# A two-layer graph attention kernel: units of two pairs of heads in three blocks, in place of six steps of one pair

### What is the reference?

```python
h = jnp.maximum(_layernorm(x, axis=-1), 0.0)
x = x + _L0_gnn_ref(h, adj, gamma, beta, w_qkv, w_out, b_out)   # LN, 8 heads
h = jnp.maximum(_layernorm(x, axis=-1), 0.0)
x = x + _L1_gnn_ref(h, adj, Wq, Wk, Wv, Wo, bo)                 # 4 heads
# in each: softmax(where(mask, q k^T / 8, very low)) v, then the output projection
```

### What does the change do?

The three blocks of a turn each handle a unit of two pairs, four heads. In block `b` PE does the attention of the unit in front, the scores of the unit behind (both pairs), and then the transposes of the block's own unit, two heads after the first job and two after the next. Each of four banks serves a head's scores and, once DVE has taken these, the transposes of the same head of the unit before; the attention's bank holds two pairs side by side. DVE writes the masked scores into `probs` and ACT exponentiates them in place. High and low parts of the attention and the reciprocals of the sums go by two pairs and by pairs instead of by pairs and by heads. The normalisation of the second layer's input moves from the start of the next turn to the third block. The orders on ACT, DVE and PE are written out by hand.

```diff
-    EARLY = [[("qk0", 0)], [("turn1", 0), ("out1", 0)], [("qk1", 0)], [("qk0", 3)], [("v0", 0)], [("out0", 0)]]
-    LATE = [[("qk0", 1)], [("qk0", 2)], [("v1", 0)], [("qk1", 1)], [("v0", 1), ("turn0", 0)], []]
+    SECTIONS = [
+        [("turn1", 0), 0, 1, ("out1", 0), 2, 3, ("qk1", 0), ("qk1", 1), ("qk0", 0)],
+        [("v1", 0), 0, 1, ("qk0", 1), 2, 3, ("qk0", 2), ("qk0", 3)],
+        [("out0", 0), 0, 1, ("v0", 0), 2, 3, ("v0", 1), ("turn0", 0)],
+    ]
...
-        scores = [bank("scores_even"), bank("scores_odd")]
-        turned = [bank("turned_even"), bank("turned_odd")]
+        head_bank = [bank(f"head{h}") for h in range(HEADS)]
...
# ACT, block 0 (blocks 1 and 2 alike, with v1 and three qk0, with two v0 and turn0)
+                attended_high(turn, 0)
+                exps(turn, 0, 0)
+                job(turn, "turn1", 0)
+                exps(turn, 0, 1)
+                copy_turned(turn, 0, 0)
+                copy_turned(turn, 0, 1)
+                exps(turn, 0, 2)
+                copy_turned(turn, 0, 2)
+                copy_turned(turn, 0, 3)
+                exps(turn, 0, 3)
+                job(turn, "qk1", 0)
+                job(turn, "qk1", 1)
+                job(turn, "qk0", 0)
...
# DVE, blocks 0 and 2
+                attended_low(turn, 0)
+                take_scores(turn, 0, 0)
+                job(turn, "turn1", 0)
+                take_scores(turn, 0, 1)
+                make_mask1(turn)
+                invert(turn, 0, 0)
+                job(turn, "out1", 0)
+                norm0_x(turn)
+                invert(turn, 0, 1)
+                job(turn, "qk1", 0)
+                job(turn, "qk1", 1)
+                job(turn, "qk0", 0)
...
+                attended_low(turn, 2)
+                take_scores(turn, 2, 0)
+                take_scores(turn, 2, 1)
+                norm0_apply(turn)
+                job(turn, "out0", 0)
+                norm1_moments(turn)
+                invert(turn, 2, 0)
+                invert(turn, 2, 1)
+                norm1_apply(turn)
+                job(turn, "turn0", 0)
+                h0_low(turn)
...
# PE
+            def turn_probs(turn, b, h):
+                half = turn.half(b)
+                pe.wait_ge(probs_written, after(turn, lambda n: heads_through(n, b, h)))
+                pe.wait_ge(least_written, after(turn, lambda n: heads_through(*unit_behind(n, b), h)))
...
             def one_turn(turn):
-                for s in range(STEPS):
-                    if has_step(turn, s):
-                        score(turn, s)
-                    if has_step_before(turn, s):
-                        turn_probs(turn, s)
-                    for j in EARLY[s]:
-                        job(turn, j)
-                    if has_step_before(turn, s):
-                        attend(turn, s)
-                    for j in LATE[s]:
-                        job(turn, j)
+                for b in range(BLOCKS):
+                    attend(turn, b)
+                    score(turn, b, 0)
+                    score(turn, b, 1)
+                    for item in SECTIONS[b]:
+                        if item in range(HEADS):
+                            turn_probs(turn, b, item)
+                        else:
+                            job(turn, item)
```

More of the change, by code:

```diff
@@ L51, in graph_attention @@
     PAIRS1 = INNER1 // PAIR
-    STEPS = PAIRS0 + PAIRS1
+    assert PAIRS0 == 4 and PAIRS1 == 2
+    BLOCKS = 3
+    HEADS = 4
     SCALE = HEAD ** -0.5
@@ L130, in has, with has_unit, has_behind, has_in_front @@
             return exists(self.first + shift)
+        def has_unit(self, b):
+            return unit_exists(self.first, b)
+        def has_behind(self, b):
+            return unit_exists(*unit_behind(self.first, b))
+        def has_in_front(self, b):
+            return unit_exists(*unit_in_front(self.first, b))
+        def half(self, b):
+            return (BLOCKS * self.first + b) % 2
     def after(turn, f):
@@ L325, in graph_attention, with attended_parts @@
         block = ctx.enter_context(nc.Block())
[L327 to L334, removed]
+        def attended_parts(b, layer0, layer1):
+            if b == 0:
+                return layer1[:, :, :].rearrange("p k n -> p (k n)")
+            return layer0[:, 2 * (b - 1):2 * b, :].rearrange("p k n -> p (k n)")
         @block.sync
@@ L376, in _, with normalize @@
                                channel_multiplier=1).then_inc(constants, 1)
[L378 to L383, removed]
+            def normalize(turn, b, pair):
+                half = turn.half(b + 1)
+                pool.wait_ge(inverse_written, after(turn, lambda n: 2 * units_before(*unit_behind(n, b)) + pair + 1))
+                for h in (2 * pair, 2 * pair + 1):
+                    head = probs[:, half, h, :, :]
+                    pool.tensor_tensor(head, head, inverse[:, half, h, :].unsqueeze(2).to_broadcast([P, T, N]),
                                        ALU.mult).then_inc(probs_written, 1)
             def scale1(turn):
-                pool.wait_ge(mid_moments, graphs(turn, -1))
+                pool.wait_ge(mid_moments, graphs(turn, 0))
                 pool.tensor_tensor(eps_term[:, 2, :], moments[:, 2, :, 1], eps_tile[:, :], ALU.add)\
                     .then_inc(eps1_written, 1)
-                pool.wait_ge(eps1_written, graphs(turn, -1))
+                pool.wait_ge(eps1_written, graphs(turn, 0))
                 pool.tensor_tensor(ln_scale[:, 1, :], eps_term[:, 2, :], minus_half[:, :],
@@ L412, in one_turn @@
             def one_turn(turn):
-                for s in range(STEPS):
[L414 to L424, removed]
+                for b in range(BLOCKS):
+                    if b == 0 and turn.has(0):
                         if turn.first == 0:
@@ L433, in one_turn @@
                                            ALU.add).then_inc(residual0_written, 1)
-                    if s == 3 and turn.has(2):
-                        scale0(turn)
-                    if has_step(turn, s):
-                        normalize(turn, s)
+                    if b == 1 and turn.has(-1):
+                        old = past(turn, lambda n: bank_jobs_through(n, ("out1", 0)))
+                        if old is not None:
+                            pool.wait_ge(job_drained[JOBS["out1", 0][0]], old)
+                        pool.wait_ge(job_drained[JOBS["out0", 0][0]], drained(turn, ("out0", 0), later=1))
+                        pool.tensor_tensor(residual1[:, :, :], x_mid[:, :, :], bias1_rows[:, :, :],
+                                           ALU.add).then_inc(residual1_written, 1)
+                    if b == 2 and turn.has(2):
+                        scale0(turn)
+                    if turn.has_behind(b):
+                        normalize(turn, b, 0)
+                    if b == 2 and turn.has(0):
+                        scale1(turn)
+                    if turn.has_behind(b):
+                        normalize(turn, b, 1)
             run(pool, one_turn)
@@ L454, in weights_high, with exps @@
                 act.activation(hi[:, :, queries:], raw[:, :, queries:], ACT.Copy).then_inc(w_high, 1)
[L456 to L462, removed]
+            def exps(turn, b, h):
+                if not turn.has_behind(b):
+                    return
+                half = turn.half(b + 1)
+                act.wait_ge(least_written, after(turn, lambda n: heads_through(*unit_behind(n, b), h)))
@@ L467, in exps @@
                 last.then_inc(exps_written, 1)
[L469 to L483, removed]
@@ L485, in job, with copy_turned, attended_high @@
-            def job(turn, j):
-                name, p = j
+            def copy_turned(turn, b, h):
+                if not turn.has_unit(b):
+                    return
+                act.wait_ge(turned_done, after(turn, lambda n: heads_through(n, b, h)))
+                act.activation(probsT[:, h, :, :], head_bank[h][:, :].rearrange("p (t n) -> p t n", t=T),
+                               ACT.Copy).then_inc(probsT_written, 1)
+            def attended_high(turn, b):
+                if not turn.has_in_front(b):
+                    return
+                act.wait_ge(attended_done, after(turn, lambda n: units_through(*unit_in_front(n, b))))
+                act.activation(attended_parts(b, attn0_hi, attn1_hi), attended[:, :], ACT.Copy).then_inc(attn_high, 1)
@@ L487, in job @@
+            def job(turn, name, p):
+                j = (name, p)
                 b, g_shift = JOBS[j]
-                even = (turn.first + g_shift) % 2
                 if not turn.has(g_shift):
@@ L512, in job, with split_here @@
                                    ACT.Copy).then_inc(job_drained[b], 1)
+            def split_here(turn, b):
+                if (turn.first, b) in SPLIT_AT:
+                    weights_high(SPLIT_AT[turn.first, b])
             def one_turn(turn):
@@ L526, in one_turn @@
                     act.dma_start(adj1[:, :, :], turn.rows(adj_d, -1)).then_inc(adj1_loaded, 16)
```

(218 more changed lines are left out.)

126 lines of the change are left out of this document (42 added, 84 removed), and 6 rows, old and new, of the table JOBS.

### Where does the old version spend its time?

One profiled execution on the slowest core, in us unless ns is written; L12 is line 12 of the kernel. 1 busy time (PEld: TensorE's weight loads), 2 busy tenths in 40 slices (PEclk: granted clock), 3 DMA queues, 4 the chain that ended last, 5 costly groups with the idle time before them and its releaser, 6 DMA issues.

```text
span 1245.3 us, 31812 instructions
## 1 busy us (share of the span) xinstructions
PE 1183.9 (95%) x9856; PEld 974.2 (78%) x9856; DVE 854.0 (69%) x3463; ACT 848.7 (68%) x2472; POOL 548.9 (44%) x650
## 2 busy tenths in 40 slices
PE   4899999999999999999999999999999999999986
PEld 3678887887878878787887878878788787888864
DVE  5677776676767677676776767677676776776553
ACT  2677776676767677676676767767676776777673
POOL 1344544444444444444444444444344444445452
PEclk9999999999999999999999999999999999999997
DMA  4001100101000101010001001001001011000000
GB/s 154 25 18 31 32 23 14 30 26 30 22 24 19 30 26 30 22 27 16 28 28 30 21 16 28 28 28 30 22 13 30 26 30 31 21 13 23 20 10 19
DMA packets 45809, 34.00 MB, mean 27 GB/s; under 512 B 19344, under 2 KB 44688, under 8 KB 45712
## 3 DMA queue, kind: packets, MB, share of 16 engines
q1 hardware_dynamic: 27728, 28.32, 7.5%
q10 hardware_dynamic: 17984, 4.72, 1.6%
HBM read 24.64 MB, written 8.39 MB: 27 GB/s over the span
## 4 chain that ended last, share of the span: by engine, by line
PE 84%; issue 6%; POOL 4%; DVE 3%; ACT 2%; DMA 0%; DVEq 0%; POOLq 0%; ACTq 0%
PE jobs L827 42%; PE attended L818 14%; PE scores_even L777 10%; PE turned_even L792 7%; PE turned_odd L792 7%; POOL probs L383 3%; PE jobs L900 2%; PE scores_odd L777 2%; DVE stats L609 1%; ACT probs L464 1%; POOL ln_scale L392 1%; ACT attn_hi L483 0%; DVE moments L614 0%; DMA x_in<-in_x 0%; DVE masked L580 0%
## 5 line engine op out<-in xcount | busy, mean ns | idle before, releaser
L383 POOL TENSOR_TENSOR probs<-probs,inverse 128x512 f32<-128x512 f32 x384 | 399.2, 1040 | 573.9 <-DVE inverse L596 572.6
L464 ACT ACTIVATE probs<-masked,least 128x256 f32<-128x256 f32 x768 | 382.5, 503 | 55.4 <-DVE least L580 53.4
L818 PE MATMUL attended<-probsT,values 128*64 128x256 f32 x1536 | 209.9, 394 | 6.7 <-ACT probsT L474 6.7
L474 ACT ACTIVATE probsT<-turned_even 128x512 f32<-128x512 f32 x192 | 114.3, 595 | 140.5 <-PE turned_even L792 140.5
L596 DVE RECIPROCAL inverse<-sums 128x2 f32<-128x2 f32 x384 | 62.4, 163 | 154.4 <-ACT probs L464 154.4
L580 DVE CUSTOM_DVE_ANT_0 masked<-scores_even,mask 128x256 f32<-128x256 f32 x384 | 146.7, 419 | 31.3 <-issue 31.3
L827 PE MATMUL jobs<-h0T_hi,weights_hi 128*128 128x256 f32 x512 | 156.6, 306 | 7.8 <-DVE weights_lo L555 6.1
L464 ACT ACTIVATION_READ_ACCUMULATOR probs<-masked,least 128x1 f32 x768 | 147.9, 193 | 0.0
L818 PEld LDWEIGHTS attended<-probsT,values 128*64 128x64 f32 x1536 | 94.5, 137 | 68.1 <-issue 21.0
L580 DVE CUSTOM_DVE_ANT_0 masked<-scores_odd,mask 128x256 f32<-128x256 f32 x384 | 146.5, 419 | 0.0
L827 PE MATMUL jobs<-h0T_hi,weights_lo 128*128 128x256 f32 x512 | 145.0, 283 | 0.0
(11 more groups left out here) (86 smaller groups left out, 3345.3 us busy)
## 6 DMA issues: line engine op xcount, KB each, us to landing
x_in<-in_x SPq DMA_DIRECT2D x32, 256.0 KB, 2.8
x_again<-in_x SPq DMA_DIRECT2D x32, 256.0 KB, 2.7
out_x<-y SPq DMA_DIRECT2D x32, 256.0 KB, 2.2
adj<-in_adj ACTq DMA_DIRECT2D x64, 64.0 KB, 2.0
weights<-in_w SPq DMA_DIRECT2D x1, 1024.0 KB, 6.0
weights<-in_w SPq DMA_DIRECT2D x1, 768.0 KB, 10.6
weights<-in_w SPq DMA_DIRECT2D x1, 512.0 KB, 8.2
bias_rows<-in_bias ACTq DMA_DIRECT2D x2, 256.0 KB, 7.0
```

The costliest lines, as they stand in the source:

```text
L383: pool.tensor_tensor(pair, pair, inverse[:, s % 2, head, :].unsqueeze(2).to_broadcast([P, T, N]), ALU.mult).then_inc(probs_written, 1)
L464: last = act.activation(probs[:, s % 2, head, t, :], masked[:, s % 2, head, t, :], ACT.Exp, bias=least[:, s % 2, head, t:t + 1], scale=-1. ...
L474: act.activation(probsT[:, k, head, :, :], turned[head][:, :].rearrange("p (t n) -> p t n", t=T), ACT.Copy).then_inc(probsT_written, 1)
L818: last = pe.matmul(attended[HEAD * head:HEAD * (head + 1), 0:N], v, probsT[:, k, head, t, :], start=(t == 0), stop=(t == T - 1))
```

### What were the times without the change?

| what | before |
|---|---|
| median of 3 runs (lowest to highest) | 1246.59 us (1246.41 to 1246.89) |
| profiled execution: its time, its span | 1246.99 us, 1245.3 us |
| granted clock of TensorE | 0.992 |
| busy: PE, PEld | 1183.9 us (95%), 974.2 us (78%) |
| busy: DVE, ACT, POOL | 854.0 us (69%), 848.7 us (68%), 548.9 us (44%) |
| chain that ended last | PE 84%, issue 6%, POOL 4%, DVE 3%, ACT 2% |
| in it, by line | jobs L827 42%, attended L818 14%, scores_even L777 10%, turned_even and turned_odd L792 7% each |
| PE waiting for POOL's probs, over the span | 14.5 us (turned_even), 12.5 us (turned_odd) |
| PE busy in the first 40 us, in the last 66 us | 21.04 us, 50.64 us |
| copy of a transposed head (ACT L474), mean | 595 ns and 593 ns |

### What happened to the run time?

New time over old: 1.0042, so close to no change.

Against the kernel before on the same chip the changed kernel takes 1250.15 us (median of 8 runs, 1249.75 to 1254.03) where the one before takes 1245.97 us (8 runs): a ratio of 1.0042, 95% interval 1.003 to 1.0053. It is slower by about 4 us. The profiled execution has a span of 1250.5 us and took 1252.22 us.

The account below looks back on a forecast made before the run. TensorE was taken to bound mid-run; 1.3 to 1.8 us of switches and 0.8 of POOL waits saved, about 1.5 lost in new waits, net 0.6 to 1.1 us over 32 turns: 1246.6 - 25, about 1222 us, range 1178 to 1262.

Parts of the forecast that it names:

- Fewer changes of kind of work: On TensorE, grouping scores and attention in three blocks instead of six steps was to save 1.3 to 1.8 us a turn.
- entering them twice in a block: Transposes entered twice per block, counted within the 0.8 to 0.95 us of switches in each of three blocks.
- The waits for POOL's probabilities: Most of 27 us of waits for POOL's probabilities was to go, as a unit has a whole block: 0.8 us a turn.
- The shared banks: In block 0 transposes wait until DVE has taken the new scores: 1 to 2 us a turn, about 1.5.
- the start, assumed unchanged: Fill and drain, before and after the middle of the run, were to take as long as before.
- The strongest way to the other side: Block 0's takes, copies and exponentials hold TensorE 3 us a turn, ending near 1265 us; chance of slower 0.23.
- The late start: Part of the slower case: block 0's lateness is handed from block to block, the time ending near 1265 us.

### Why was the prediction wrong?

A time of 1222 us was forecast, faster with a chance of 0.70; the kernel took 1250.15 us, slower by 0.42% and within the range given (1178 to 1262). The main cause: the change does make TensorE's turn shorter, by about 3.4 us, and gives all of it back in waits of about 3.4 us a turn in block 0, which come from the order of the work on DVE, ACT and POOL. With that order changed in three places, and units, banks and matmuls as they were, the kernel took 1169.72 us, 6.1% less than the kernel before.

- "Fewer changes of kind of work save 1.3 to 1.8 us a turn": right in kind, too small. By the pieces of the trace a turn without waits takes 34.1 us (11.1, 11.6 and 11.4 for the three blocks) against 36.4 before, so 2.3 us, of which 1.0 is the transposes. The forecast counted entering them twice in a block as a cost, but behind a job the entry is free: eight took 0.87 us, twice the 0.44 us of four, where behind the scores they had taken 1.03. The kernel with the order changed in three places took 34.8 us a turn, so it has 1.6 of the 2.3 us, with 0.5 us still lost to transposes that follow DVE's takes. The Trainium skill, TensorEngine Tiling (Array Packing), Key Properties, says that changing the tiling mode drains TensorE. The trace agrees: twelve job matmuls on the whole array take 1.42 us behind transposes and 1.59 to 1.62 behind scores or attention, which use half of its rows or columns.
- "The waits for POOL's probabilities go, 0.8 us a turn": right, and also too small. Before, turns of 36.4 and 38.6 us alternated, so the mean lay 1.1 us above a turn in which nothing waits; in the longer one TensorE waited 0.9 and 0.7 us for POOL. After, it no longer waits for POOL in mid-run. That POOL accounts for the whole 1.1 us is read from the trace alone, and was not tried.
- "The shared banks cost 1 to 2 us of waiting in block 0, about 1.5": this is the step that failed. The place and the mechanism were named; the size was less than half of what it is, about 3.4 us a turn. In the turn read piece by piece it was 3.2: 1.8 us ahead of the first transposes, and the rest ahead of the second and in transposes that follow DVE's takes of the scores one by one. The prediction names the late pieces of block 2 on DVE but shows no working for their size, and has nothing for the time in which an engine stands still or for the loads. The trace shows both: DVE idle for 2.98 us until the fourth head's exponentials were done, ACT idle for 2.04 us until turn0 (the transposed input of the first layer), then two load issues of 0.39 and 0.38 us in front of the attention's copy, then on DVE a low part of 1.09 us. With the normalisation and turn0 moved ahead of the reciprocal that waits for those exponentials, and POOL's scale ahead of its first pair, the kernel took 1204.54 us, 45.6 us less.
- With these sizes the sum is 3.4 - 2.3 - 1.1, about nothing; the stores give 0.08 us more a turn, and the difference is within the rounding of the pieces. Over 28 turns the 0.08 is 2.2 us; the start, assumed unchanged, took 4.5 us more and the end 1.4 us less. Together these make the 5.2 us between the two spans. Most of the 4.5 us is the same waits: with the normalisation and turn0 moved ahead, the start took 0.4 us more than before the change.
- "The strongest way to the other side: block 0 holds TensorE for 3 us a turn": this is what happened in block 0. The late start was not handed on, as TensorE waits in no other block of mid-run. The price was put at 1265 us because the savings beside it were taken too small; at the measured savings it comes out near even.
- The granted clock was not in the prediction. The changed kernel has ten stretches of some 3 us at 1.2 GHz in mid-run where the one before has two. They cost little here: its turns with such a stretch took 37.6 us on the mean and the others 37.5, since the second wait of block 0 is gone where the clock fell. But they hide what half a repair is worth: with both takes ahead of turn1's low part and nothing else, a turn at the full clock fell to 36.7 us on the mean, 18 of 28 turns had a stretch at 1.2 GHz and took 37.9, and the kernel still took 1244.86 us.

### What carries over to other kernels?

When a change lets several engines share a buffer in turn, don't sum the work that stands ahead of the release; walk each engine's order up to it and add the time in which it stands still for another, since one wait in the wrong place (here a reciprocal ahead of a normalisation that didn't need it) holds up all that is queued behind it. A profile with less busy time on the bounding engine and the same total says that the gain is there and is lost in a wait: look for the one place in a period where the chain leaves that engine. Try the repairs of such a wait together as well as one by one: here two of the three gave 5 and 9 us by themselves, one 45.6 and all three 80, and the clock still fell in the kernels that kept a long wait.

### What did the runs show of the hardware?

TensorE's clock fell to 1.2 GHz after short waits. In the changed kernel TensorE stood for 2.14 us before the transposes at 595.49 us; the stretches of 1 us from 594 us on (columns: stretch and its length, busy time of PE, PEld, DVE, ACT and POOL, the granted clock as a share of the full 2.4 GHz, DMA share, GB/s):

```profile
594.00:595.00 1.00, 0.00 (x0) 0.00 (x0) 0.96 (x3) 0.01 (x1) 0.00 (x0) 1.00 0.28 62
595.00:596.00 1.00, 0.51 (x3) 0.52 (x4) 1.00 (x7) 0.53 (x3) 0.00 (x0) 0.62 0.00 0
596.00:597.00 1.00, 1.00 (x6) 1.00 (x5) 0.12 (x2) 1.00 (x5) 0.00 (x0) 0.50 0.00 0
597.00:598.00 1.00, 1.00 (x7) 1.00 (x6) 0.93 (x3) 1.00 (x6) 0.00 (x0) 0.50 0.00 0
598.00:599.00 1.00, 1.00 (x8) 1.00 (x8) 1.00 (x7) 1.00 (x4) 0.00 (x0) 0.67 0.00 0
```

It did not fall after every such wait: behind 1.82 us at 633.19 us and 2.14 us at 670.72 us it stayed full. In the changed kernel it fell in 10 of 28 turns, with the loads moved (waits up to 1.6 us) in 12, and with the second wait gone and the first left in 18, where a turn with a fall took 1.3 us more on the mean (37.9 against 36.7 us). With the normalisation and turn0 moved ahead, where no wait was over 0.8 us, and with all three orders changed it did not fall at all in mid-run. Why it falls in some turns and not in others stays open.

A load's issue held the engine that issued it: 0.39 and 0.38 us for two on ACT, with the attention's copy queued behind them, and moving them saved about 0.5 us of a turn at the full clock. The Trainium skill, DMA: Bandwidth & Descriptors, Issuing engines are not separate DMA queues, calls this time usually small beside the transfer. The trace agrees (0.4 us where these loads land in 1.9 us); what counts is what is queued behind it.
